# Two bias additions and the weight loads of a transformer kernel's final stage go to the attention stage, and clamps take one VectorE operation

**Profile.** One profiled execution on the slowest core, in us unless ns is written; L12 is line 12 of the kernel. 1 busy time (PEld: TensorE's weight loads), 2 busy tenths in 40 slices (PEclk: granted clock), 3 DMA queues, 4 the chain that ended last, 5 costly groups with the idle time before them and its releaser, 6 DMA issues. The chain is left out here.

```text
span 4423.3 us, 102146 instructions
## 1 busy us (share of the span) xinstructions
PE 3821.0 (86%) x34585; PEld 2944.5 (67%) x34585; DVE 3506.6 (79%) x5625; ACT 2425.2 (55%) x4104; POOL 2748.3 (62%) x2140
## 2 busy tenths in 40 slices
PE   5659999999999999999999757892399999999945
PEld 3427777767777777777777655781267777777734
DVE  4558888878878887888887457647799999999957
ACT  4725555545555555565555114541178888788833
POOL 5667777767777777777784173346445555555532
PEclk8879999999999999999999878995599999999956
DMA  6258788877886887888875557864355444554410
GB/s 248 105 127 162 165 175 169 159 167 158 172 174 145 172 171 151 176 163 162 178 165 127 163 156 198 204 164 126 108 136 130 131 128 132 130 134 126 109 34 26
DMA packets 1234042, 655.42 MB, mean 148 GB/s; under 512 B 1087569, under 2 KB 1160401, under 8 KB 1228606
## 3 DMA queue, kind: packets, MB, share of 16 engines
q1 hardware_dynamic: 1216606, 604.77, 59.3%
q0 software_dynamic: 9216, 22.03, 1.6%
q10 hardware_dynamic: 7760, 22.55, 1.4%
HBM read 185.32 MB, written 142.34 MB: 74 GB/s over the span
## 5 line engine op out<-in xcount | busy, mean ns | idle before, releaser
L116 PE MATMUL a_pa<-a_pTh,a_ch 125*128 125x224 f16 x3072 | 797.8, 260 | 22.8 <-issue 12.5
L2175 POOL TENSOR_TENSOR b_pTl<-b_pe,b_pTh 125x1344 f16<-125x1344 f32 x192 | 540.1, 2813 | 427.4 <-ACT b_pTh L2234 394.6
L118 PE MATMUL a_pa<-a_pTh,a_cl 125*128 125x224 f16 x3072 | 797.2, 260 | 0.0
L117 PE MATMUL a_pa<-a_pTl,a_ch 125*128 125x224 f16 x3072 | 796.9, 259 | 0.0
L707 ACT ACTIVATE a_pr<-a_pr,a_nmax 112x1500 f32<-112x1500 f32 x256 | 395.1, 1543 | 562.2 <-DVE a_nmax L786 562.2
L835 POOL TENSOR_TENSOR a_ksq<-a_kb 125x512 f32<-125x512 f32 x384 | 435.6, 1134 | 280.3 <-DVE a_kb L768 204.9
L852 POOL TENSOR_TENSOR a_kb<-a_kb,a_rk 125x512 f32<-125x512 f32 x384 | 510.5, 1330 | 68.5 <-POOL a_kb L852 34.3
L786 DVE CUSTOM_DVE_ANT_0 a_pr<-a_ps,a_mask 112x1500 f32<-112x1500 f32 x256 | 439.6, 1717 | 126.9 <-PE a_ps L118 126.8
L800 DVE SCALAR_TENSOR_TENSOR a_pl<-a_pr,a_inv,a_ph 112x1500 f16<-112x1500 f32 x256 | 509.7, 1991 | 12.7 <-ACT a_ph L714 12.0
L2280 DVE TENSOR_REDUCE b_mx<-b_ps 112x3 f32<-112x1500 f32 x256 | 438.9, 1714 | 51.3 <-PE b_ps L2357 50.8
L2227 ACT ACTIVATE b_pe<-b_pt 125x448 f32<-125x448 f32 x768 | 393.8, 542 | 110.6 <-PE b_pt L2379 105.3
(11 more groups left out here) (427 smaller groups left out, 10880.7 us busy)
## 6 DMA issues: line engine op xcount, KB each, us to landing
b_ks<-b_kn SPq DMA_DIRECT2D x768, 93.8 KB, 2.2
scratch_cT<-a_cT SPq DMA_DIRECT2D x64, 768.0 KB
b_cT<-scratch_cT SPq DMA_DIRECT2D x32, 1536.0 KB
a_ctx<-ctx SPq DMA_DIRECT2D x128, 360.0 KB
scratch_xd<-q_zero ACTq DMA_DIRECT2D x4, 4736.0 KB, 29.7
scratch_yd<-e_y SPq DMA_DIRECT2D x74, 256.0 KB, 2.4
scratch_oT<-a_ot SPq DMA_DIRECT2D x16, 896.0 KB, 4.4
m_oT<-scratch_oT SPq DMA_DIRECT2D x16, 896.0 KB
```

Of the source, the lines that this page charges most:

```text
L116: nc.tensor.matmul(out, a_hi, b_hi, start=start, stop=False)
L117: nc.tensor.matmul(out, a_hi, b_lo, start=False, stop=False)
L118: return nc.tensor.matmul(out, a_lo, b_hi, start=False, stop=stop)
L2175: nc.gpsimd.tensor_tensor(pTl[:, n % 2, :, 0:RP], pe_[:, n % NP], pTh[:, n % 2, :, 0:RP], ALU.subtract).then_inc(s["l_pool"], 1)
```

**Old kernel.**

| | before |
|---|---|
| median of 3 runs | 4425.81 us (4424.48 to 4431.74) |
| profiled execution, its own time | 4425.01 us |
| its span | 4423.3 us |
| attention, 3600 to 4230 us: busy PE, DVE, ACT, POOL | 618.0, 573.4, 509.7, 367.9 us |
| final stage, 4247 to 4282 us (loads and weights): busy PE, DVE | 4.7, 22.0 us |
| final stage, 4290 to 4420 us (tiles): busy PE, DVE, ACT, POOL | 70.5, 107.1, 42.3, 40.7 us |
| the same stretch: granted TensorE clock | 0.64 |

**Task.**

```python
def _qdq(x):                                    # int8 per row
    s = jnp.maximum(jnp.max(jnp.abs(x), axis=-1, keepdims=True) / 127.0, 1e-08)
    return jnp.clip(jnp.round(x / s), -127.0, 127.0) * s
# cross attention
q = _qdq(x) @ _qdq(wq).T + bq
kv = cond @ wkv.T + bkv
k, v = jnp.split(kv, 2, axis=-1)
attn = jax.nn.softmax(jnp.einsum('bnhd,bmhd->bhnm', q, k) * scale, axis=-1)
o = jnp.einsum('bhnm,bmhd->bnhd', attn, v).reshape(B, N, C)
x = x + _qdq(o) @ _qdq(wp).T + bp
# feed-forward, x normalised by a layer norm first
x_q = fake_quant(norm(x), s1, -8, 7)            # clip(round(x / s), lo, hi) * s
h = x_q @ fake_quant(W1, sw1, -8, 7).T + fake_quant(b1, s1 * sw1, -2**31, 2**31 - 1)
h_q = fake_quant(relu(h), s2, 0, 15)
x = x + h_q @ fake_quant(W2, sw2, -8, 7).T + fake_quant(b2, s2 * sw2, -2**31, 2**31 - 1)
```

**Patch.** The loads of `wp`, `W1`, `W2`, `b1`, `b2` and the two activation scales are issued in the attention stage, behind its third batch's step, into tiles that live from before the attention. `bp` is added to all residual rows by GpSimd at the attention stage's start, in four operations; the value bias is added by GpSimd to each half batch of the attention's result (64 additions of 112x128). In the final stage's `quantise_o` and `quantise_x` one VectorE operation clamps between MAGIC plus the two bounds, and ScalarE takes MAGIC off as it writes the f16 tile.

```diff
@@ -2043,6 +2043,7 @@
         qs = a.sb("b_qs", [KS + 2, 2, 2, 4, RP], F16)
+        br = a.sb("b_br", [RP, 2, H])
         pe_ = a.sb("b_pe", [KP, NP, KT, RP])
@@ -2057,12 +2058,13 @@
         w_in, b_in = a.sem("b_w_in"), a.sem("b_b_in")
+        r_in, f_in = a.sem("b_r_in"), a.sem("b_f_in")
         ctx_in = [a.sem(f"b_ctx_in{i}") for i in range(2)]
...
         names = ("w_turned w_hi w_lo scores_done max_ready max_own shift_ready x_done x_taken p_hi l_dve l_pool "
-                 "values_done o_copied inv_ready o_own o_taken ot_free work_done k_hi v_hi work_taken own padded")
+                 "values_done o_copied inv_ready o_own o_scaled x_biased o_taken ot_free work_done k_hi v_hi work_taken own padded")
         s = {n: a.sem("b_" + n) for n in names.split()}
@@ -2083,6 +2085,17 @@
                 sp.dma_start(bk[:, 0], io.bkv[0:H].rearrange("(c p) -> p c", p=128)).then_inc(b_in, 16)
+
+            def load_final():
+                sp.dma_start(g.w1[:], io.W1.rearrange("(c p) n -> p c n", p=128)).then_inc(f_in, 16)
+                sp.dma_start(g.w2[:], io.W2.rearrange("(c p) n -> p c n", p=128)).then_inc(f_in, 16)
+                sp.dma_start(g.wp[:], io.wp.rearrange("(c p) n -> p c n", p=128)).then_inc(f_in, 16)
+                with nc.allow_non_contiguous_dma(reason="1024 values"):
+                    sp.dma_start(g.b1[:], io.b1.rearrange("(c p) -> p c", p=128)).then_inc(f_in, 16)
+                sp.dma_start(g.b2[:], io.b2.rearrange("(a n) -> a n", a=1).to_broadcast([TT, H])).then_inc(f_in, 16)
+                for n, v in enumerate((io.s1, io.s2)):
+                    sp.dma_start(g.acts[:, n:n + 1],
+                                 v.rearrange("(a n) -> a n", a=1).to_broadcast([128, 1])).then_inc(f_in, 16)
 
@@ -2119,6 +2132,8 @@
             load_q(0, 0)
+            for n, v in enumerate((io.bkv[H:2 * H], io.bp)):
+                sp.dma_start(br[:, n], v.rearrange("(a n) -> a n", a=1).to_broadcast([RP, H])).then_inc(r_in, 16)
             for i in range(2):
@@ -2145,12 +2160,14 @@
                 step((b, b % 2, b // 2))
+            load_final()
             with sp.Fori(0, (B - 6) // 2) as i:
...
             store(B - 1, (B - 1) % 2)
+            sp.wait_ge(f_in, 16 * 7)
             for k in range(2):
@@ -2163,6 +2180,14 @@
             nc.gpsimd.memset(ks[KS:KS + 2], 1.0).then_inc(s["padded"], 1)
+            pool.wait_ge(s["padded"], 5)
+            passed(pool, p_gate)
+            pool.wait_ge(r_in, 32)
+            for t in range(0, NT, 4):
+                wait(pool, s["x_biased"], t // 4)
+                nc.gpsimd.tensor_tensor(g.xs[:, t:t + 4], g.xs[:, t:t + 4],
+                                        br[:, 1:2].to_broadcast([RP, 4, H]), ALU.add).then_inc(s["x_biased"], 1)
+            pool.wait_ge(s["x_biased"], NT // 4)
 
@@ -2187,7 +2212,11 @@
                     nc.gpsimd.tensor_tensor(both, both, inv[:, n].unsqueeze(2).to_broadcast([RP, 4, 32]),
-                                            ALU.mult).then_inc(s["o_taken"], 1)
+                                            ALU.mult).then_inc(s["o_scaled"], 1)
+                    pool.wait_ge(s["o_scaled"], 2 * b + n + 1)
+                    passed(pool, p_gate)
+                    nc.gpsimd.tensor_tensor(both, both, br[:, 0, 128 * n:128 * n + 128]
+                                            .rearrange("p (r d) -> p r d", d=32), ALU.add).then_inc(s["o_taken"], 1)
                     pool.wait_ge(s["o_taken"], 2 * b + n + 1)
@@ -2404,19 +2433,15 @@
         yt = a.sb("f_yt", [TT, 2, H])
-        wp = a.sb("f_wp", [128, KC, H])
+        wp, w1, w2, b1, b2, sc = g.wp, g.w1, g.w2, g.b1, g.b2, g.acts
         wpn = a.sb("f_wpn", [128, KC, H])
...
         wa = a.sb("f_wa", [128, 2, KC])
-        w1 = a.sb("f_w1", [128, FB, H])
-        w2 = a.sb("f_w2", [128, KC, F])
         w1n = a.sb("f_w1n", [128, FB, H], F16)
...
         w2T = a.sb("f_w2T", [128, FB, H], F16)
-        b1 = a.sb("f_b1", [128, FB])
-        rows = a.sb("f_rows", [TT, 3, H])
-        sc = a.sb("f_sc", [128, 16])
+        big = a.sb("f_big", [TT, 1])
         mx = a.sb("f_mx", [128, 2])
@@ -2442,13 +2467,13 @@
         pH = [a.ps(f"f_pH{i}", [128, 4, TT]) for i in range(2)]
-        w_in, gate = a.sem("f_w_in"), a.sem("f_gate")
+        gate = a.sem("f_gate")
         o_in = [a.sem(f"f_o_in{i}") for i in range(2)]
...
                  "var rstd xq_ready xT_done xT_taken h_done hq_ready z_done out_ready "
-                 "prep ob_ready xr_ready xb_ready relu_done quant_o resid quant_x quant_h")
+                 "prep o_clamped x_clamped xb_ready relu_done quant_o resid quant_x quant_h")
         s = {n: a.sem("f_" + n) for n in names.split()}
@@ -2459,16 +2484,6 @@
         def _(sp):
-            sp.dma_start(wp[:], io.wp.rearrange("(c p) n -> p c n", p=128)).then_inc(w_in, 16)
-            sp.dma_start(w1[:], io.W1.rearrange("(c p) n -> p c n", p=128)).then_inc(w_in, 16)
-            sp.dma_start(w2[:], io.W2.rearrange("(c p) n -> p c n", p=128)).then_inc(w_in, 16)
-            with nc.allow_non_contiguous_dma(reason="1024 values"):
-                sp.dma_start(b1[:], io.b1.rearrange("(c p) -> p c", p=128)).then_inc(w_in, 16)
-            for n, v in enumerate((io.bkv[H:2 * H], io.bp, io.b2)):
-                sp.dma_start(rows[:, n], v.rearrange("(a n) -> a n", a=1).to_broadcast([TT, H])).then_inc(w_in, 16)
-            for n, v in enumerate((io.s1, io.s2)):
-                sp.dma_start(col(n), v.rearrange("(a n) -> a n", a=1).to_broadcast([128, 1])).then_inc(w_in, 16)
-
             def load(t, k, _):
@@ -2488,13 +2503,6 @@
 
-            def bias_o(t, k, half):
-
-                pool.wait_ge(o_in[k], 16 * half + 16)
-                nc.gpsimd.tensor_tensor(ot[:, k], ot[:, k], rows[:, 0], ALU.add).then_inc(s["ob_ready"], 1)
-                xrow = g.xs[:, ds(t, 1), :].rearrange("p a n -> p (a n)")
-                nc.gpsimd.tensor_tensor(xrow, xrow, rows[:, 1], ALU.add).then_inc(s["xr_ready"], 1)
-
             def rstd(t, k, _):
@@ -2502,9 +2510,9 @@
                 xrow = g.xs[:, ds(t, 1), :].rearrange("p a n -> p (a n)")
-                nc.gpsimd.tensor_tensor(xr[:, k], xrow, rows[:, 2], ALU.add).then_inc(s["xb_ready"], 1)
-
-            pipeline(pool, NT, [(rstd, 1), (bias_o, 3)])
+                nc.gpsimd.tensor_tensor(xr[:, k], xrow, b2[:], ALU.add).then_inc(s["xb_ready"], 1)
+
+            pipeline(pool, NT, [(rstd, 1)])
 
@@ -2527,6 +2535,14 @@
 
+            def whole_o(t, k, _):
+                act.wait_ge(s["o_clamped"], t + 1)
+                nc.scalar.activation(oq[:, k], ob[:], ACT.Identity, bias=big[:]).then_inc(s["oq_ready"], 1)
+
+            def whole_x(t, k, _):
+                act.wait_ge(s["x_clamped"], t + 1)
+                nc.scalar.activation(xq[:], xn[:], ACT.Identity, bias=big[:]).then_inc(s["xq_ready"], 1)
+
             def relu(t, k, _):
@@ -2537,12 +2553,12 @@
 
-            pipeline(act, NT, [(take_x, 0), (relu, 0), (take_o, 2)])
+            pipeline(act, NT, [(take_x, 0), (whole_o, 2), (relu, 0), (take_o, 2), (whole_x, 1)])
 
...
             own = Counted(dve, s["dve"])
-            dve.wait_ge(w_in, 16 * 9)
+            own(nc.vector.memset(big[:], -MAGIC))
             nc.vector.tensor_reduce(mx[:, 0:1], w1[:], AX.XY, ALU.max, apply_absolute_value=True)\
@@ -2563,11 +2579,11 @@
 
-            for b, r, rows_ in ((b1[:], R1, 128), (rows[:, 2], R2, TT)):
+            for b, r, rows_ in ((b1[:], R1, 128), (b2[:], R2, TT)):
                 own(nc.vector.tensor_scalar(b, b, col(r, rows_), -2.0 ** 31, ALU.mult, ALU.max)).done()
...
                 round_any(nc, own, b, tmp[0:rows_, :, 0:b.shape[1]])
-            own(nc.vector.tensor_scalar(rows[:, 2], rows[:, 2], col(P2, TT), None, ALU.mult)).done()
+            own(nc.vector.tensor_scalar(b2[:], b2[:], col(P2, TT), None, ALU.mult)).done()
             for c in range(KC):
@@ -2576,25 +2592,24 @@
 
-            def quantise_o(t, k, _):
+            def quantise_o(t, k, half):
                 q = Counted(dve, s["quant_o"])
-                q.n = 6 * t
-                dve.wait_ge(s["ob_ready"], t + 1)
+                q.n = 5 * t
+                dve.wait_ge(o_in[k], 16 * half + 16)
                 wait(dve, s["oq_ready"], t)
...
                 q(nc.vector.tensor_scalar(ob[:], ot[:, k], recip, MAGIC, ALU.mult, ALU.add)).done()
-                q(nc.vector.tensor_scalar(ob[:], ob[:], MAGIC, 127.0, ALU.subtract, ALU.min)).done()
+                nc.vector.tensor_scalar(ob[:], ob[:], MAGIC + 127.0, MAGIC - 127.0, ALU.min,
+                                        ALU.max).then_inc(s["o_clamped"], 1)
                 q(nc.vector.tensor_scalar(recip, scale, 1 / WS, None, ALU.mult)).done()
-                nc.vector.tensor_scalar(oq[:, k], ob[:], -127.0, None, ALU.max).then_inc(s["oq_ready"], 1)
 
...
                 xrow = g.xs[:, ds(t, 1), :].rearrange("p a n -> p (a n)")
-                dve.wait_ge(s["xr_ready"], t + 1)
```

(12 more changed lines are left out.)

**After the run.** Run time stayed within half a per cent, down by 0.42%.

The changed kernel takes 4411.76 us (median of 6 runs, 4407.49 to 4418.91), the kernel before 4427.24 us (median of 6). The ratio is 0.9958, with a 95% interval of 0.9948 to 0.9968: 14 to 23 us faster, with 18.6 us in the middle. By the two medians alone it is 15.5 us, a ratio of 0.9965, which lies inside the interval. The profiled execution of the changed kernel took 4411.67 us, with a span of 4409.9 us.

A forecast was written before the change was run, and what follows sets the result against it. It took the tiles as bound by a loop through VectorE, TensorE close behind, and TensorE as busy 618 of 630 us in attention. 4425.8 - 11 - 13.5 - 1 + 3 = 4403.3 us; range 4391 to 4416 us.

The forecast's parts named there:

- Loads: Final stage's start: with the weights already resident, VectorE starts right behind the barrier; 11 us taken off.
- the first tile's bias addition: Final stage, first tile: its bias addition is gone, which saves another 1 us.
- The turn: Final stage's tiles: a turn goes from 8.5 to 7.6 us, 0.9 less; 15 turns give 13.5 us.
- VectorE's saving: Final stage's turn: clamp (0.70 us), a short operation (about 0.3) gone, remaining operations shorter; alone about 1.5 us less.
- the 0.6 us given back to TensorE's side: Final stage's turn: ScalarE's subtraction, 0.55 us with hand-over, before the transpose; turn shrinks 0.9 us, not about 1.5.
- The second layer: Final stage's turn: TensorE's second layer, put at 1.95 us, follows ScalarE's subtraction in the longer loop.
- What GpSimd's additions did to VectorE: Final stage: VectorE's 112x256 operations take 0.70 us beside GpSimd's bias additions; the remaining ones get shorter without them.
- I charge 3 us: Attention stage: 3 us lost, as the small additions may slow VectorE and 2.3 MB of loads share the DMA engines.
- The additions' size: Attention stage: 64 small additions of about 0.4 us each, 26 us of GpSimd, which idles 262 of 630 us.
- The way to slower that was named: Attention stage: each addition stalls the lists by 0.5 us, 32 us over 64; about 4432 us; chance of slower 0.05.

**Why the sum came near and two of its terms did not.**

The change makes the kernel 15.5 us faster by the medians (4427.24 to 4411.76 us). In the two traces the final stage is 31.0 us shorter and the attention stage 13.0 us longer. The main cause of the gain is that the weights are there when the final stage begins (12 us) and that its turns are shorter (18.3 us); what it loses, it loses because GpSimd's additions stand in front of work that TensorE waits for. The forecast was 4403 us, with 4391 to 4416 us as the range; it summed up 25.5 us of gain and 3 us of loss. That the time fell inside the range owes something to luck: the loss was 10 us larger than forecast, and the gain 5.5 us larger too.

- **Loads: as forecast.** It said that VectorE would start right behind the barrier, for 11 us. The weights' part of the final stage went from 36.4 to 23.7 us; Of that, 12 us are the wait for the loads: VectorE's first maximum now starts 0.1 us behind the stage's first issue, not 12.1 us. The other 0.7 us is the first tile's bias addition, forecast at 1 us. With both biases put back, but the loads left in the attention stage, that stage took 1085.6 us against 1084.6: the loads are close to free there.
- **The turn: right in kind, too small in size.** It said that a turn (the work on one tile) would go from 8.5 to 7.6 us, 0.9 us less, as ScalarE's subtraction makes TensorE's side the longer loop. TensorE's side did become the longer loop: its wait for VectorE's quantised hidden layer is 0.6 us in 95, against 4.8 us before and 6.3 us in the kernel with the old clamps. But the sizes were taken from one turn, a longer one than most. On average over 15 turns a turn took 8.03 us before and 6.82 us after, 1.2 us less, and the tiles 18.3 us less instead of 13.5. VectorE's saving was well forecast at 1.5 us: the four operations of the layer norm's quantisation took 0.64, 0.70, 0.70 and 0.51 us on average and the three that are left take 0.43, 0.68 and 0.29, which with the one short operation gone (0.29 us) is 1.4 us. The mis-sized term is the 0.6 us given back to TensorE's side; about 0.2 us was. The second layer, put at 1.95 us, kept TensorE busy for 1.61 us a tile before and 1.60 us after (18.5 us over 92 matmuls and 20.8 us over 104, eight to a tile). That is 0.35 us of the 0.8 us between 7.6 and 6.82; the rest stays open. The granted clock from 4305 to 4390 us was 0.72 after and 0.66 before, so more of this stretch ran at 2.4 GHz in place of 1.2 GHz; the second layer's busy time does not show it.
- **What GpSimd's additions did to VectorE: right.** It said that VectorE's operations would be shorter once the additions beside them were gone. With both additions back in the loop the tiles took 7.5 us more; the clamp took 0.70 us beside one of them and 0.29 us without. Before the change it started 0.23 us behind GpSimd's addition and ended 0.16 us behind that addition's end. The Trainium skill, "SBUF — State Buffer", section "Who interferes with whom", says that a VectorE instruction in a mode that uses both its ports and a GpSimd instruction exclude each other for the whole instruction, and that whoever came first keeps the ports. The 0.70 us, with its end just behind GpSimd's, agree with that; in which mode the clamp ran, no row shows.
- **The attention stage: the step that failed is "I charge 3 us".** It lost 13.0 us, 11.3 of them in the batches. The additions' size was well forecast (0.4 us each; 0.45 us, the median, measured), and GpSimd has idle time enough (busy 373 of 600 us with them). But idle time of an engine in total says nothing of the place where work is put. The list has a half batch's scaling directly ahead of a low part whose input is ready 1.4 us before, so with the addition in between GpSimd starts that low part 0.63 us later. TensorE, busy 99%, now waits for such a part 13 times between 3350 and 4200 us, 4.1 us in all, where no such wait is listed before, and its waits together go from 4.1 to 8.0 us. That is about half of what the batches lose there (an estimate of 7 to 8 us, from 8.5 us over the first 30 intervals between batches); no listed wait of its matmuls carries the other half. With the same additions moved behind that low part, where GpSimd waits 6 to 7 us anyway, the batches lost 0.8 us and the kernel took 4401.4 us. So it is shown that the place costs, and only in part by which wait.
- **The way to slower that was named was real, but smaller.** It was that each addition stalls the nearly full attention stage by 0.5 us, 32 us in all. Measured are 11.3 us over 64 additions, 0.18 us each.

The change as a whole gains less than its parts could. With both biases back in the final stage, and only the loads moved and the clamps changed, the kernel took 4406.6 us. So moving the biases, as the change does it, did not pay: by the traces it lost 12.0 us in the attention stage for 8.2 us gained in the final one, and by the medians 5.2 us, though the intervals of the two ratios overlap (0.9936 to 0.9965, and 0.9948 to 0.9968).

Open: the batches' 11.3 us include 2.5 us in the last one. From the last batch but one to the last it is 28.35 us before, 30.82 after and 28.88 with the additions in the gap. The granted clock differs there too: 0.70, 0.56 and 0.71, and the same 311 matmuls kept TensorE busy for 21.9, 25.0 and 21.4 us. But with the change's additions and the old clamps it is 30.82 us as well, at a clock of 0.60 and with 23.8 us busy. So the clock can have a part in the 2.5 us, and how large a part is not shown, nor why the clock was lower. The start of the attention stage differs by up to 8.3 us between the traces, in code that is the same.

**What to carry to other kernels.**

Before work goes to an engine that is idle a third of the time, look at its list at the very place: what comes next there, whether its input is ready already, and who waits for it. Put ahead of an item that is ready, added work makes that item late: here 0.63 us, of which about 0.3 us a batch reached the stage's time. In front of a wait of several microseconds it cost next to nothing. And price a stage at full use by its busiest engine's waits, not by the helper's idle share.

**What the runs showed of the hardware.**

A small VectorE operation can last until the GpSimd instruction beside it ends. VectorE writes the shift of four heads in 0.17 us at the median of 64, but took 1.50 us once, until GpSimd's subtraction ended (VectorE, then GpSimd, in the changed kernel):

```profile
4217.62 1.50 DVE L2316 TENSOR_SCALAR b_sh<-b_m 112x4 f16<-112x4 f32 x1
```

```profile
4216.36 2.73 POOL L2200 TENSOR_TENSOR b_pTl<-b_pe,b_pTh 125x1344 f16<-125x1344 f32 x1 [0.60 <-POOL b_pTl L2200]
```

4216.36 + 2.73 = 4219.09 us, and the VectorE operation ended at 4219.12 us. The other way round, GpSimd's bias addition has a median of 0.454 us and took up to 1.702 us:

```profile
L2218 POOL TENSOR_TENSOR b_ot<-b_ot,b_br x64: 452/454/1702, 3254.2 to 4259.3; 112x128 f32<-112x128 f32 x64
```

The long one started 0.17 us behind a VectorE subtraction and ended 0.31 us behind its end:

```profile
4250.99 1.56 DVE L2326 TENSOR_TENSOR b_pTl<-b_pe,b_pTh 125x1344 f16<-125x1344 f32 x1 [4.89 <-PE b_po L2424]
```

```profile
4251.16 1.70 POOL L2218 TENSOR_TENSOR b_ot<-b_ot,b_br 112x128 f32<-112x128 f32 x1 [0.18 <-POOL b_ot L2214]
```

The Trainium skill, "SBUF — State Buffer", section "SBUF: two separate sides", says that the port pair which GpSimd shares with VectorE is an "exclusive lock, not a bandwidth split". An operation on four elements a partition that ends with a 2.73 us instruction agrees with that. All the same the additions' load on VectorE was not what the attention stage lost: with the additions moved, GpSimd had as much to do, and the batches kept the pace of before to 0.8 us.
